# Routed expert weights in four pieces, later scatters and reordered first loads in an attention and mixture-of-experts layer on eight cores

### Which function is being tuned?

```python
x = x + attn(layernorm(x))        # 16 heads, 8 chunks of 256 positions, scores scaled by lam
x = x + ffn(layernorm(x))

def ffn(x_flat):                  # 8 experts, top 2, I = 1408; shared expert, 2816
    scores = softmax(x_flat @ gate_w.T)
    w = scores * one_hot(top_k(scores, 2)).sum(axis=1)
    g, u = split(einsum('nh,eih->nei', x_flat, experts_gate_up))
    out = einsum('neh,ne->nh', einsum('nei,ehi->neh', silu(g) * u, experts_down), w)
    shared = silu(x_flat @ shared_gate_w.T) * (x_flat @ shared_up_w.T) @ shared_down_w.T
    return out + sigmoid(x_flat @ shared_expert_gate_w.T) * shared
```

### What was edited?

The row of an expert is cut in four pieces (8192, 8192, 6144 and 11264 columns), each with its own DRAM tensors, its own semaphores per half and its own request per block. In a block, GpSimd now asks for piece 0 after the first group of matmuls, for piece 1 after the second, for the down piece of the half just left after `down(b - 1)`, and for piece 2 after the third. `gate_up(b, q)` waits for piece q alone. The scatter of block b - 2 is issued at the end of block b, where before that of block b - 1 was issued in its middle. The first expert of HI gets its down piece in three loads, one ahead of block 0 and two in it; pieces 1, 2 and 3 of the first expert of LO are loaded after blocks 0, 1 and 2.

```diff
@@ -29,9 +29,10 @@
 NBLK = 39
 SPL = 21
-NPIECE = (8192, 14336, 11264)
+NPIECE = (8192, 8192, 6144, 11264)
 P1 = NPIECE[0]
-P2 = NPIECE[0] + NPIECE[1]
+PM = NPIECE[0] + NPIECE[1]
+P2 = PM + NPIECE[2]
 ROW = sum(NPIECE)
 NW = 768
 OOB = 4095
...
@@ -308,8 +309,8 @@
     SLICES = [(k, q, c0, c1) for k in range(6) for q, c0, c1 in (
-        (0, 0, 4096), (0, 4096, 8192), (1, 0, 3584), (1, 3584, 7168), (1, 7168, 10752),
-        (1, 10752, 14336))]
+        (0, 0, 4096), (0, 4096, 8192), (1, 0, 4096), (1, 4096, 8192), (2, 0, 3072),
+        (2, 3072, 6144))]
     def gu_off(i, kc, up):
@@ -318,7 +319,7 @@
         return q * 8192 + kc * 2 * w + up * w + r * 128
     def d_off(i):
-        return NPIECE[0] + NPIECE[1] + i * 1024
+        return P2 + i * 1024
     t_uses = [("x", 0)]
...
@@ -667,7 +668,8 @@
                         eng.wait_ge(S["su"], 77)
                         load_w(HI, d_edw[0:128, :], 0, P1, "sWa0")
-                        load_w(HI, d_edw[0:128, :], P1, P2, "sWb0")
+                        load_w(HI, d_edw[0:128, :], P1, PM, "sWb0")
+                        load_w(HI, d_edw[0:128, :], PM, P2, "sWc0")
                         eng.wait_ge(S["tf"], 1)
                         eng.wait_ge(S["sZP"], 16)
                         gather(0)
@@ -684,12 +686,12 @@
                 col = WDN[:, blk(b):blk(b) + 1] if slot(b) else WUP[:, blk(b) - 1:blk(b)]
-                o = (LO if slot(b) else HI) + (0, P1, P2)[q]
+                o = (LO if slot(b) else HI) + (0, P1, PM, P2)[q]
                 eng.indirect_dma_start(
                     WS[:, o:o + NPIECE[q]], None, d_wb[q][:],
                     bass.IndirectOffsetOnAxis(ap=col, axis=0),
                     bounds_check=last_row, oob_is_err=False
-                ).then_inc(S["sW%s%d" % ("abc"[q], slot(b))], 16)
+                ).then_inc(S["sW%s%d" % ("abcd"[q], slot(b))], 16)
             def scatter(b):
                 eng.wait_ge(S["rye"], 2 * b + 2)
@@ -703,18 +705,7 @@
                     d_out[:], bass.IndirectOffsetOnAxis(ap=IXU[:, k:k + 1], axis=0),
                     YB[b % 4], None, compute_op=ALU.add).then_inc(S["sSA"], 16)
-
-
-            eng.wait_ge(S["su"], 88)
-            load_w(LO, d_edw[128:256, :], 0, P1, "sWa1")
-            load_w(LO, d_edw[128:256, :], P1, P2, "sWb1")
-            for t in range(12, 16):
-                add_shared(t)
-            load_w(HI, d_edw[0:128, :], P2, ROW, "sWc0")
-            for b in range(2, 5):
-                gather(b)
-            eng.wait_ge(S["rtab"], 1)
-            for b in range(NBLK):
+            def turns(b):
                 nb = after(b)
@@ -723,20 +714,52 @@
                     for e_ in may_need(nb):
                         eng.wait_ge(S["sCV%d" % CORDER.index(e_)], 96)
                     weights(nb, 0)
+                if b == 0:
+                    hi_down(1)
                 if b + 5 < NBLK:
                     if b:
                         eng.wait_ge(S["xt"], b)
                     gather(b + 5)
+                eng.wait_ge(S["ru"], 3 * b + 2)
+                if nb:
+                    weights(nb, 1)
+                if b == 0:
+                    hi_down(2)
                 if b:
                     eng.wait_ge(S["rd"], 2 * b)
                     if after(b - 1):
-                        weights(after(b - 1), 2)
-                    scatter(b - 1)
-                if b == 2:
-                    load_w(LO, d_edw[128:256, :], P2, ROW, "sWc1")
+                        weights(after(b - 1), 3)
+                eng.wait_ge(S["ru"], 3 * b + 3)
                 if nb:
-                    eng.wait_ge(S["ru"], 3 * b + 3)
-                    weights(nb, 1)
+                    weights(nb, 2)
+                if b >= 2:
+                    scatter(b - 2)
+
+            def hi_down(i):
+
+                load_w(HI, d_edw[0:128, :], *cols(P2, ROW)[i], "sWd0")
+
+
+
+            eng.wait_ge(S["su"], 88)
+            load_w(LO, d_edw[128:256, :], 0, P1, "sWa1")
+            for t in range(12, 15):
+                add_shared(t)
+            eng.wait_ge(S["sd"], 32)
+            for b in range(2, 5):
+                gather(b)
+            hi_down(0)
+            add_shared(15)
+            eng.wait_ge(S["rtab"], 1)
+            turns(0)
+            load_w(LO, d_edw[128:256, :], P1, PM, "sWb1")
+            turns(1)
+            load_w(LO, d_edw[128:256, :], PM, P2, "sWc1")
+            turns(2)
+            load_w(LO, d_edw[128:256, :], P2, ROW, "sWd1")
+            for b in range(3, NBLK):
+                turns(b)
+            scatter(NBLK - 2)
             scatter(NBLK - 1)
             eng.wait_ge(S["sSA"], 16 * NBLK)
...
@@ -1048,8 +1071,7 @@
                 base = LO if slot(b) else HI
                 if q == 0:
                     eng.wait_ge(S["xte"], b + 1)
-                if q < 2:
-                    eng.wait_ge(S["sW%s%d" % ("ab"[q], slot(b))], 16 * (nth(b) + NPC[q]))
+                eng.wait_ge(S["sW%s%d" % ("abc"[q], slot(b))], 16 * (nth(b) + NPC[q]))
                 gb, ub = (PB[0], PB[1]) if k % 2 == 0 else (PB[2], PB[3])
                 if k >= 2:
                     eng.wait_ge(S["rsil"], k - 1)
@@ -1067,7 +1089,7 @@
             def down(b):
                 base = LO if slot(b) else HI
-                eng.wait_ge(S["sWc%d" % slot(b)], 16 * (nth(b) + NPC[2]))
+                eng.wait_ge(S["sWd%d" % slot(b)], 16 * (nth(b) + NPC[3]))
                 eng.wait_ge(S["hte"], 3 * b + 3)
                 for hf in (0, 1):
                     if b:
...
```

More of the change, by code:

```diff
@@ L87, in build_nc @@
     d_ffnw = [nc.dram_tensor(f"ffnw{q}", [NW, NPIECE[q]], F32, kind="ExternalInput")
-              for q in range(3)]
+              for q in range(4)]
     d_edw = nc.dram_tensor("edw", [256, ROW], F32, kind="ExternalInput")
@@ L104, in build_nc @@
     d_out = nc.dram_tensor("out", [T + 128, C], F32, kind="ExternalOutput")
-    d_wb = [nc.dram_tensor(f"wb{q}", [NW, NPIECE[q]], BF16) for q in range(2)] + [d_ffnw[2]]
+    d_wb = [nc.dram_tensor(f"wb{q}", [NW, NPIECE[q]], BF16) for q in range(3)] + [d_ffnw[3]]
     d_xn = nc.dram_tensor("xnd", [T + 128, C], BF16)
@@ L884, in s_chunk @@
                     eng.wait_ge(S[{0: "sPA", 4: "sPB", 11: "sLA", 15: "sLB"}[i]],
-                                16 * NPC[i % 11 // 4])
+                                16 * len(cols(*((0, P1), (P1, P2))[i % 11 // 4])))
                 if c >= 2:
@@ L909, in s_down @@
                 if tg == 0:
-                    eng.wait_ge(S["sPC"], 16 * NPC[2])
-                    eng.wait_ge(S["sLC"], 16 * NPC[2])
+                    eng.wait_ge(S["sPC"], 16 * NPC[3])
+                    eng.wait_ge(S["sLC"], 16 * NPC[3])
                     eng.wait_ge(S["x2"], 32)
@@ L1669, in prep_in_maps @@
         ffnw0=np.ascontiguousarray(rowsw[128:896, 0:P1]),
-        ffnw1=np.ascontiguousarray(rowsw[128:896, P1:P2]),
-        ffnw2=np.ascontiguousarray(rowsw[128:896, P2:ROW]),
+        ffnw1=np.ascontiguousarray(rowsw[128:896, P1:PM]),
+        ffnw2=np.ascontiguousarray(rowsw[128:896, PM:P2]),
+        ffnw3=np.ascontiguousarray(rowsw[128:896, P2:ROW]),
         edw=np.concatenate([rowsw[0:128], rowsw[896:1024]], axis=0),
```

### What does the profiler show before the change?

The page is one execution under the profiler, slowest core; times in us unless marked ns, Lnnn a source line. Parts: engine busy times, 40 slices in busy tenths (PEclk is TensorE's granted clock), DMA queues, the critical chain, the costliest instruction groups (busy, mean ns, idle before and its releaser), DMA issues.

```text
span 1599.4 us, 24763 instructions; the slowest of 8 cores (1564.4 to 1599.4 us)
## 1 busy us (share of the span) xinstructions
PE 1455.5 (91%) x8183; PEld 726.2 (45%) x8183; DVE 518.2 (32%) x1114; ACT 415.6 (26%) x826; POOL 420.5 (26%) x441
## 2 busy tenths in 40 slices
PE   4999999988689999999999958999999699979995
PEld 1544555544444444444444424454455355535543
DVE  3577665553113132152121112222222122212222
ACT  4477665663331011011011011111111111111110
POOL 3143344442210110110110313333333233333321
PEclk9999999987789999999999979999999899989998
DMA  9855556859689589489439956498639844983752
GB/s 192 150 134 125 118 102 120 161 116 198 129 136 121 75 98 110 69 97 109 68 58 166 168 106 100 75 232 229 110 48 290 224 53 94 277 203 59 200 91 40
DMA packets 49690, 209.91 MB, mean 131 GB/s; under 512 B 18368, under 2 KB 18624, under 8 KB 43392
## 3 DMA queue, kind: packets, MB, share of 16 engines
q0 software_dynamic: 41744, 181.91, 63.6%
q1 hardware_dynamic: 5520, 18.02, 4.0%
q10 hardware_dynamic: 2304, 8.39, 1.3%
HBM read 611.08 MB, written 76.81 MB: 430 GB/s over the span
## 4 chain that ended last, share of the span: by engine, by line
PE 77%; DMA 15%; issue 3%; POOL 2%; DVE 1%; ACT 1%; ACTq 0%; DVEq 0%; POOLq 0%; SPq 0%
PE pb L746 73%; DMA big<-wb,big 11%; DMA big<-wv 2%; DMA xnd<-big 1%; PE pb L1041 1%; PE pb L1000 1%; DMA out<-big 1%; PE pb L1032 1%; DMA big<-x 1%; POOL out L702 1%; ACT big L1190 0%; PE pb L973 0%; DVE big L1237 0%; PE pb L843 0%; DVE mxb L1484 0%
## 5 line engine op out<-in xcount | busy, mean ns | idle before, releaser
L746 PE MATMUL pb<-big 128*128 128x512 bf16 (+3 forms) x6666 | 1348.5, 361 | 69.0 <-DMA big<-wb,big 58.8
L746 PEld LDWEIGHTS pb<-big 128*128 128x128 bf16 (+1 forms) x6666 | 602.7, 99 | 740.5 <-issue 141.0
L1237 DVE TENSOR_TENSOR big<-big,pb 128x512 bf16<-128x512 bf16 (+1 forms) x207 | 136.1, 658 | 616.4 <-PE pb L746 386.7
L1102 ACT ACTIVATE big<-pb 128x512 bf16<-128x512 f32 (+1 forms) x237 | 137.4, 580 | 694.6 <-PE pb L746 660.1
L1240 DVE TENSOR_SCALAR big<-pb,big 128x512 f32<-128x512 f32 x110 | 82.6, 751 | 256.7 <-PE pb L746 250.1
L1102 ACT ACTIVATE big<-pb,negb,lcols 128x256 bf16<-128x256 f32 x256 | 123.3, 566 | 48.0 <-PE pb L746 47.7
L1216 ACT COPY big<-pb 128x1024 bf16<-128x1024 bf16 x39 | 39.5, 1012 | 291.4 <-PE pb L1032 287.8
L570 POOL TENSOR_TENSOR big<-big 128x512 bf16<-128x512 bf16 x64 | 66.4, 1038 | 171.7 <-DVE big L1476 87.1
L688 POOL DMA_INDIRECT big<-wb,big x74 | 74.9, 1013 | 122.8 <-issue 83.5
L688 POOL DMA_INDIRECT big<-ffnw,big x37 | 36.6, 989 | 244.4 <-PE pb L746 238.2
L702 POOL DMA_INDIRECT out<-big x39 | 62.6, 1604 | 84.4 <-DMA out<-big 48.3
(11 more groups left out here) (87 smaller groups left out, 591.1 us busy)
## 6 DMA issues: line engine op xcount, KB each, us to landing
wb<-ffnw POOLq DMA_DIRECT2D x24, 896.0 KB, 24.4
big<-x SPq DMA_DIRECT2D x32, 512.0 KB, 8.7
wb<-ffnw POOLq DMA_DIRECT2D x12, 1024.0 KB, 26.0
out<-big ACTq DMA_DIRECT2D x16, 512.0 KB, 3.3
big<-shw POOLq DMA_DIRECT2D x8, 896.0 KB, 19.2
big<-edw POOLq DMA_DIRECT2D x8, 896.0 KB
xnd<-big POOLq DMA_DIRECT2D x16, 256.0 KB, 6.0
big<-shw POOLq DMA_DIRECT2D x4, 1024.0 KB, 17.5
```

The lines of the kernel that those rows point to most:

```text
L746: return eng.matmul(out, lhsT, rhs, start=start, stop=stop, skip_group_check=True)
L1102: return eng.activation(out, in_, func, bias=bias, scale=scale)
L1237: return eng.tensor_tensor(out, a, b, op)
```

### How long did it take before?

| what | value |
|---|---|
| median of 3 runs | 1599.44 us (1594.95 to 1601.72) |
| profiled execution, its own time | 1600.97 us |
| span of its slowest core, core 1 | 1599.4 us |
| spans of the eight cores | 1564.4 to 1599.4 us |
| TensorE matmul busy | 1455.5 us (91%) |
| VectorE, ScalarE, GpSimd busy | 518.2, 415.6, 420.5 us |
| software DMA queue q0 | 181.91 MB, 63.6% of 16 engines' span |

### What was predicted before the run?

The prediction took the matmul engine, stopping for routed weights behind GpSimd's one software queue, to bound the stretch the change touches. It summed 1599.4 - 20 (start) - 20 (expert changes) + 5 (tail) = 1564 us, range 1548 to 1588.

### Did it help?

Change in run time: -1.4%.

| what | before | after |
|---|---|---|
| median | 1598.45 us (4 runs) | 1577.80 us (4 runs, 1573.02 to 1578.75) |
| profiled execution, its own time | 1600.97 us | 1573.02 us |
| span of the slowest core, core 1 | 1599.4 us | 1571.4 us |
| spans of the eight cores | 1564.4 to 1599.4 us | 1550.7 to 1571.4 us |

The ratio is 0.9855, with a 95% interval of 0.9835 to 0.9876: 1.45% faster, 20.7 us by the medians. The profiled execution after is the fastest of its four, so its 28.0 us against before overstate the gain.

A forecast was written before the change was run, and what follows sets the result against it.

The forecast's parts named there:

- The matmul engine bounds the stretch: Behind the shared expert: the matmul engine bounds, stopping for routed weights, 58.8 us in eight waits on the slowest core.
- The 14336 columns land late because they stand behind a down piece: Expert changes: the 14336-column piece, asked for at a block's end behind a down piece, lands after 30.48 us.
- Of 32 us of other waits 20 go: Waits other than the early ones, some 32 us: 20 us expected gone, slow clock included.
- At the start, 20 of about 30 us go: First routed blocks: of three early waits and their slow clock, about 30 us, reordered first loads remove 20 us.
- Tail plus 5 us: Kernel end: scatters wait for each other and one more is left when block 38 ends, adding an estimated 5 us.
- The scatter's wait no longer holds up requests: Expert changes: the scatter's wait stops holding up requests; no size of its own was given.
- The added request costs GpSimd about 1 us a block, hidden: Each block: the added request costs GpSimd about 1 us, hidden, so it adds nothing to the sum.
- The way to the other side: Queue's total work decides every wait, splitting only moves waits; added requests and longer tail give 1609 us; slower given 0.05.

### Why was the prediction right in direction and too high in size?

The kernel became 20.7 us faster (ratio 0.9855, 0.9835 to 0.9876). The main cause: the request for the second gate and up piece is issued one group of matmuls after the first, ahead of the other half's f32 down piece in GpSimd's one DMA queue, instead of behind it. With the two middle pieces asked for and waited for together at the block's end the kernel took 1595.6 us (0.9973), against 1577.8 with the whole change; the waits for gate and up pieces at expert changes were 11.4 us a core there and none with the change. With the second piece asked for late, but still ahead of the down piece, these waits were none as well, but 8.2 us a core of waits for down pieces came up and the kernel took 1594.5 us (0.9934): the order decides which piece is late, and the gain needs the early request too.

The forecast took 20 us away at the start and 20 at expert changes and added 5 for the tail: 35 less in all, 1564 us. On the slowest core 11.8 and 16.7 us of waits went and the tail grew by 5.4, 23.1 less in all, which is what this core's routed part lost (23.8 us). So the way was right and both savings too large, that at the start most of all. What the forecast did not see is that the later scatter costs more than its tail: without it the kernel took 1566.5 us. That this is close to 1564 is no merit of the forecast, which had the later scatter in it.

- The matmul engine bounds the stretch, and it stops for routed weights: right. On the slowest core these waits fell from 58.8 to 30.4 us, and its span by 28.0, of which 4.2 lie ahead of the routed blocks.
- The 14336 columns land late because they stand behind a down piece: right for the slowest core's two long waits, 24.0 of its 32.3 us, where the piece was really fetched. What it missed is that in 35 of the 38 such waits on the eight cores (12.3 of 17.1 us a core) the request had nothing to fetch: no packet of such a piece moved. One core waited 5.68 us for one, issued 3.3 us after a down piece and right behind a scatter, while 3.9 MB moved in all. There the size of the piece played no part, only its place in the queue. A smaller piece alone did not help either: with each piece waited for alone, but asked for at the block's end, the kernel stayed at 1596.2 us.
- Of 32 us of other waits 20 go, slow clock included: on the slowest core 32.3 us became 15.6, so 16.7 went. Slightly too high, because on this core both halves change their expert within about 26 us, twice, their down pieces follow each other closely, and the wait moves to them: 15.6 us in four waits, two pairs with 22 us between the two of a pair. On the six cores without this, the later waits are 0 to 0.5 us.
- At the start, 20 of about 30 us go: this is the term that was furthest off, by its size. The three early waits, 26.5 us on the slowest core, became five, 14.7 us in all: 11.8 went, hardly any slow clock with it, since sixteen matmuls still took 5.06 and 5.30 us behind two of the new waits against 3.6 at full clock. The bytes asked for before block 3 are the same, and with smaller loads between the requests TensorE waits a little in several places: 2.19, 2.86, 1.53, 4.43 and 3.72 us. The price of the moved waits was not put into the sum. With the old order of the first loads and the rest of the change the kernel took 1581.5 us: the order is worth 4 to 7 us, not 20.
- Tail plus 5 us: right. From the last matmul to the end it is 20.2 us on the slowest core, where it was 14.8.
- The scatter's wait no longer holds up requests, which was counted as a help: it did not pay with the pieces split. On the slowest core GpSimd's scatters waited 53.2 us for older scatters, 48.3 before; the mean of the eight cores did fall, from 46.2 to 32.8 us, but no time came of it. With the scatter put back in the middle of the block and all the rest of the change kept, the kernel took 1566.5 us (0.9787, 0.9755 to 0.9819), 11 us less than with the whole change. Moved alone, in the kernel before, it did help: 1595.7 us (0.9965), the waits 11.8 us a core shorter and the tail 6.8 longer. The two parts heal the same waits: the later scatter takes the scatter out from between the down piece and the request behind it (where it waits for an empty request, TensorE restarts 0.8 to 1.6 us after the down piece's last packet instead of 3.3 to 4.4), and with the pieces split that request stands ahead of both. Together only the tail of the second is left.
- The added request costs GpSimd about 1 us a block, hidden: the size is right, 37 more of them at 1.0 us, GpSimd busy 29% instead of 26%; that it is hidden, no run shows by itself.
- The way to the other side, waits only moving to later pieces and 1609 us, came true in small part: moved waits are all that is left of the later waits, 15.6 and 11.3 us on the two slowest cores, but the sum of the waits fell on every core.

What stays open: some 3 us of what putting the scatter back gains; why the start's 8 us a core of waits gave only 4 to 7 us of time; and what the four pieces gain alone, with the old scatter and the old first loads, which no run has.

### What carries over to other kernels?

In a queue that keeps order, a request with nothing to fetch costs what stands ahead of it; the packet sizes in the trace tell whether it fetched anything. Look at what was issued just before the request that an engine waits for, and move the small or early-needed one ahead of the slow transfer by asking earlier, not by asking for the slow one later. Splitting a wait does little if the pieces are still asked for at the same moment, and a step that is delayed throughout a loop is paid once more at its end.

### What did the runs show of the hardware?

- A down piece read as f32 and written as bf16 moved at about 165 GB/s (bytes as they land) with the DMA engines 0.96 busy; gate and up pieces, bf16 to bf16, moved at 301 in the 13 us before. Over the eight cores before, from the first packet to the last, the median of 53 down pieces took 17.5 us, and that of 53 pieces of 14336 columns 10.8 us. Per column the down piece occupies the queue about twice as long.
- An indirect DMA whose rows are all out of bounds still signalled only when the transfers ahead of it had landed: TensorE's wait for it ended 24 us after its issue and 3.4 us after the last packet of the down piece ahead of it, with a scatter in between.
- Accumulating scatters that wait for each other were issued 7.2 and 7.4 us apart at the kernel's end, so one more of them left over lengthened the mean tail by 5.5 us.
- The length of a wait alone does not tell whether the clock falls. After the change, behind a wait of 2.19 us, the granted clock stayed at 1.00 and sixteen matmuls took 3.61 us; behind one of 2.86 us it was 0.71 and they took 5.06, and behind one of 4.43 us 0.68 and 5.30. But before the change, behind another wait of 2.19 us, it was 0.66 for the next 2.9 us, and 38 matmuls took 10.05 us where 38 others took 8.37. What the engine had done before those waits differed; which part of it counts, no run here shows. The last two rows are of the kernel before:

```profile
920.90 3.61 PE L769 MATMUL pb<-big 128*128 128x512 bf16 x16 [2.19 <-DMA big<-wb,big]
...
927.54 5.06 PE L769 MATMUL pb<-big 128*128 128x512 bf16 x16 [2.86 <-DMA big<-wb,big]
...
946.96 5.30 PE L769 MATMUL pb<-big 128*128 128x512 bf16 x16 [4.43 <-DMA big<-wb,big]
...
947.51 8.37 PE L746 MATMUL pb<-big 128*128 128x512 bf16 x38
...
965.18 10.05 PE L746 MATMUL pb<-big 128*128 128x512 bf16 x38 [2.19 <-DMA big<-wb,big]
```
